# State space kernel: one product in four made by GpSimd, its C row sent through the bank of the B rows

## Chip, cores and metric

One core of a Trainium2 chip. The metric is the device time of one execution in microseconds (us).

## The reference

Two layers on tokens of (4, 512, 128): attention and a routed feed-forward, then a state space block and a second routed feed-forward, each with a layer norm ahead and a residual behind. The change touches the state space block alone. Cut to what matters:

```python
x_gate, x_in = split(x @ W_in)                 # (4, 512, 256) each
x_in  = conv4(silu(x_gate) * x_in) + conv_b    # depthwise, causal
delta = softplus(x @ W_delta + b_delta)
Bm, Cm = x @ W_B, x @ W_C                      # (4, 512, 16)
A = -exp(A_log)                                # (256, 16)
# over time t, for each of 256 channels and 16 states n:
h = exp(delta_t * A) * h + (delta_t * x_t) * b_t
y_t = sum over n of c_t[n] * h[:, n]
y = y + D * x_in ;  out = y @ W_out
```

## The kernel before

`state_space` works on 4 batches (b) of 512 tokens. The 256 channels are two halves of 128 partitions, so a tile of both halves is 128 x 1024 float32. The outer loop on every engine runs over `N_STEPS` = 64 steps, i = 16 b + n, one for each batch and state n. What a step does:

- TensorE (`spread_b`, `spread_c`) copies row n of B and of C to all 128 partitions by a matmul with a picking matrix. B rows go to the bank `p_b`, C rows to the bank `p_c`, one bank each. The B row is spread up to `B_LEAD` = 6 steps ahead, after the product of step i (L1533 to L1535); it waits until the row before it was copied out.
- ScalarE (`copy_b`, L1389) copies the B row to SBUF (`b_all`, four slots), `COPY_LEAD` = 2 steps ahead, then makes the decay exp(rate x A) of step i in PSUM (L1421 to L1424, two activations). The decay has two slots, so it waits for the scan of step i-2. A turn of its loop is: copy_b(i+2), decay(i), then whatever `side` names for n.
- GpSimd (L1308 to L1316) makes the inflow, dx times B row, in four slots.
- VectorE runs the scan of step i (L1279), the pieces of `side` for n, and then `see(i-1)`: state times the C row in `p_c` (L1262 to L1270, tile `seen`, two slots).
- TensorE waits for `seen(i)`, spreads the C row of i+1, does its own piece of preparation (`PE_SIDE`), and adds `seen` times `W_out` to `p_out` (L1529 to L1532: "the product" below, four matmuls in the records), then the B row for i+6.

During the steps of batch b the next batch is prepared. By n, on TensorE: 0 transposes, 1 B/C projection, 2 and 3 gate halves, 4 and 5 delta halves, 6 and 7 x halves, 8 to 11 the convolution (two of four taps at a time). On ScalarE: 3 and 4 copy the transposed tokens and B/C, 5 and 6 copy the gate halves and run silu (with a table load), 7 and 8 delta, 10 softplus as Exp and Ln (`softs`, table loads), 12 and 14 the convolved halves. On VectorE: 3 to 5 splitting B/C into three bfloat16 parts, 8 and 9 gate times x, 11 the rate. At n = 2 ScalarE copies out the result of the batch before, at n = 12 TensorE turns it back, at n = 14 VectorE adds the residual. The last batch has no preparation.

All order is written out by hand: each engine works through its own list in order, with semaphore waits between them. No DMA takes part in these loops.

Of the kernel before, what the change touches and what calls it, by code (L numbers as in the profile page):

```python
# [12 lines left out]
ALU = mybir.AluOpType  # L13
# [14 lines left out]
AHEAD = 4  # L28
QUAD = 32
# [1055 lines left out]
def state_space(nc, x_sb, C):  # L1085
# [4 lines left out]
    with ExitStack() as ctx:  # L1090
# [23 lines left out]
        state, seen = sb("state", [P, 3, HALVES, S]), sb("seen", [P, 2, HALVES, S])  # L1114
# [17 lines left out]
        b_psum, b_ready, c_psum = sem("b_psum"), sem("b_ready"), sem("c_psum")  # L1132
        decay_ready, inflow_ready = sem("decay_ready"), sem("inflow_ready")
        state_ready, seen_ready, out_psum = sem("state_ready"), sem("seen_ready"), sem("out_psum")
        outT_ready, x_done = sem("outT_ready"), sem("x_done")
# [3 lines left out]
        B_LEAD, COPY_LEAD = 6, 2  # L1139

# [49 lines left out]
        def _(dve):  # L1190
# [65 lines left out]
            normalise(nc.vector, 1)  # L1256
# [4 lines left out]
            def see(i):  # L1261

                dve.wait_ge(state_ready, i + 1)
                dve.wait_ge(c_psum, i + 1)
                if i >= 2:

                    dve.wait_ge(out_psum, (i - 2) // DS + 1 + i - 1)
                nc.vector.tensor_tensor(seen[:, i % 2, :, :], state[:, i % 3, :, :],  # L1268
                                        p_c[:].rearrange("p (o t) -> p o t", o=1)
                                        .broadcast_to([P, HALVES, S]), ALU.mult).then_inc(seen_ready, 1)  # L1270

            for i in range(N_STEPS):
# [3 lines left out]
                if i >= 3:  # L1276
                    dve.wait_ge(seen_ready, i - 2)

                nc.vector.tensor_tensor_scan(state[:, i % 3, :, :].rearrange("p h t -> p (h t)"),  # L1279
# [8 lines left out]
                if i:  # L1288
                    see(i - 1)
# [4 lines left out]
        def _(pool):  # L1294
# [6 lines left out]

            for half in range(HALVES):
# [5 lines left out]
            for i in range(N_STEPS):  # L1308
                b, n = divmod(i, DS)
                k = i % AHEAD  # L1310
                pool.wait_ge(b_ready, i + 1)
# [8 lines left out]
                if n == DS - 1 and b + 1 < B:  # L1320
                    drive(b + 1)

        @block.scalar
        def _(act):
# [11 lines left out]
            def bc_first(b):  # L1336
                full("bc", 0, b)
                if b >= 2:
                    act.wait_ge(c_psum, DS * (b - 1))
# [49 lines left out]
            def copy_b(i):  # L1389
                act.wait_ge(b_psum, i + 1)  # L1390
                if i >= AHEAD:
                    act.wait_ge(inflow_ready, i - AHEAD + 1)
                nc.scalar.copy(b_all[:, i % AHEAD, :], p_b[:]).then_inc(b_ready, 1)  # L1393
# [39 lines left out]
        def _(pe):  # L1433
# [40 lines left out]
            def spread_b(i):  # L1474

                b, n = divmod(i, DS)
                if n == 0:
                    pe.wait_ge(bc_ready, b + 1)
                if i:
                    pe.wait_ge(b_ready, i)  # L1480
                mm(p_b[:], state_rows[rows, n, :], bc[rows, b % 2, :], start=True, stop=True).then_inc(b_psum, 1)  # L1481
# [6 lines left out]

            for job, half in PREPARE[:-HALVES]:
# [5 lines left out]
            spread_b(0)  # L1495
            spread_c(0)
            spread_b(1)
            spread_b(2)
            spread_b(3)
            spread = 4  # L1500
            for i in range(N_STEPS):
# [27 lines left out]
                for half in range(HALVES):  # L1529
                    last = mm(p_out[:], w_out[:, half, :], seen[:, i % 2, half, :], start=False,  # L1530
                              stop=(n == DS - 1 and half == HALVES - 1))
                last.then_inc(out_psum, 1)  # L1532
                while spread < min(i + B_LEAD + 1, N_STEPS):  # L1533
                    spread_b(spread)
# [84 lines left out]
```

## Time and profile before

| | us |
|---|---|
| median of 3 runs | 815.79 |
| lowest, highest | 809.83, 818.36 |
| the profiled execution | 816.75 |
| its span, first to last instruction | 814.9 |
| state space stage in it, from the first scan to the last residual | 395.25 to 645.15 |

Busy in that execution, as a share of the span: TensorE matmuls 75%, VectorE 68%, ScalarE 47%, GpSimd 43%, weight loads 47%. The mean granted TensorE clock is 0.908. The shares are means over stages: attention, feed-forward, state space and feed-forward have different limits, so what counts for this change is read in the state space stage. In a timeline, the distance from the start of one instruction to the start of the next on its engine is what it costs there, as neighbours overlap a little.

### The profile page before, as it was taken

The numbers are of one execution on the slowest core, as the hardware profiler recorded it, in microseconds if no ns is written. First come the engines' busy times: TensorE is split into PE (matmuls) and PEld (weight loads), VectorE is DVE, ScalarE is ACT, GpSimd is POOL, SyncE is SP. The second block draws the span as 40 slices with busy tenths as digits, with TensorE's granted clock in tenths as the row PEclk, the third lists the DMA queues.
The fourth block names the chain that finished last, engine by engine and source line by source line (L and its number), as shares of the span: only waits on it lengthen the run. The fifth ranks groups of instructions, "written<-read, shape, count | busy, mean of one in ns | idle before, by whom it ended". The sixth has DMA issues, their size and how long they took to land. (4 is left out here: it accounts for less than half of the span.)

```text
span 814.9 us, 11234 instructions
## 1 busy us (share of the span) xinstructions
PE 609.2 (75%) x3741; PEld 382.0 (47%) x3741; DVE 554.2 (68%) x902; ACT 383.8 (47%) x722; POOL 349.6 (43%) x247
## 2 busy tenths in 40 slices
PE   2379999999985568847478889889876564988880
PEld 1136556565543567733123333333332263877770
DVE  7476686766623654434699999999999766544443
ACT  3024665655553133326369568568555212433332
POOL 6112040220000057732658668666675002777771
PEclk9998999999997579977779999999999955999996
DMA  3713031130000711220000000000000070111125
GB/s 91 231 35 127 3 117 42 40 120 4 3 1 1 284 30 45 49 78 0 0 0 1 0 1 0 0 0 1 0 1 0 13 271 16 43 45 47 46 46 164
DMA packets 34525, 40.69 MB, mean 50 GB/s; under 512 B 3888, under 2 KB 29808, under 8 KB 34352
## 3 DMA queue, kind: packets, MB, share of 16 engines
q1 hardware_dynamic: 29632, 30.74, 11.5%
q0 software_dynamic: 4608, 9.19, 4.2%
q8 instruction: 24, 0.39, 0.2%
q10 hardware_dynamic: 240, 0.20, 0.1%
q14 instruction: 21, 0.17, 0.1%
HBM read 20.12 MB, written 7.21 MB: 34 GB/s over the span
## 5 line engine op out<-in xcount | busy, mean ns | idle before, releaser
L1314 POOL TENSOR_TENSOR m_inflow<-m_dx,m_b_all 128x1024 f32<-128x1024 f32 x64 | 149.8, 2358 | 58.7 <-ACT m_b_all L1393 58.4
L1279 DVE TENSOR_TENSOR_SCAN m_state<-m_decay,m_inflow 128x1024 f32<-128x1024 f32 x64 | 145.9, 2280 | 11.1 <-ACT m_decay L1422 7.3
L978 POOL DMA_INDIRECT f_xs<-f_tokens,f_token x62 | 66.4, 1070 | 193.1 <-DVE f_token L859 174.9
L342 DVE TENSOR_REDUCE a_row_max<-a_mx 128x2 f32<-128x256 f32 (+3 forms) x128 | 102.4, 820 | 48.5 <-PE a_mx L627 48.0
L482 ACT ACTIVATE a_probs<-a_st 128x512 f32<-128x512 f32 x160 | 91.8, 596 | 78.6 <-PE a_st L599 76.3
L1530 PE MATMUL m_out<-m_seen,pack_later_f 128*128 128x512 f32 x256 | 125.0, 612 | 0.0
L1422 ACT ACTIVATE m_decay<-m_rate,m_a_neg 128x511 f32<-128x511 f32 x128 | 83.5, 689 | 3.4 <-DVE m_state L1279 3.4
L992 POOL DMA_INDIRECT f_pair_y<-f_y,f_pair x62 | 68.9, 1111 | 31.3 <-ACT f_y L950 18.8
L625 PE MATMUL a_mx<-a_KA,a_QA 96*128 96x128 bf16 (+3 forms) x256 | 68.2, 320 | 17.5 <-DMA a_QA<-a_parts 13.3
L889 DVE TENSOR_TENSOR f_hid<-f_sg,f_p_u 128x384 f32<-128x384 f32 x62 | 34.4, 554 | 68.0 <-PE f_p_u L1055 68.0
L1268 DVE TENSOR_TENSOR m_seen<-m_state,m_c 128x1024 f32<-128x1024 f32 x64 | 76.8, 1200 | 0.7 <-PE m_c L1486 0.5
L1530 PEld LDWEIGHTS m_out<-m_seen,pack_later_f 128*128 128x128 f32 x256 | 49.7, 196 | 50.6 <-issue 49.2
L597 PE MATMUL a_st<-a_QA,a_KA 99*128 99x512 bf16 (+3 forms) x256 | 67.1, 307 | 7.3 <-ACT a_probs L482 7.1
L1393 ACT COPY m_b_all<-m_b 128x512 f32<-128x512 f32 x64 | 37.4, 584 | 69.6 <-PE m_b L1481 69.6
L882 DVE COPY f_w_now<-f_w_all 128x1152 f32 x62 | 48.2, 777 | 25.4 <-issue 16.2
L1486 PE MATMUL m_c<-m_bc,pack_later_bf 96*128 96x512 bf16 x64 | 25.1, 392 | 45.9 <-DVE m_seen L1268 45.6
L235 POOL TENSOR_TENSOR a_rest<-a_feat,a_parts 128x512 f32<-128x512 f32 x12 | 14.4, 1202 | 97.4 <-DVE a_parts L332 97.4
L1055 PE MATMUL f_p_g<-f_xsT,f_w_now 128*128 128x128 f32 x372 | 55.6, 288 | 0.0
L627 PE MATMUL a_mx<-pack_first_bf 128*128 128x128 bf16 x256 | 54.3, 231 | 0.0
L1055 PE MATMUL f_p_u<-f_xsT,f_w_now 128*128 128x128 f32 x372 | 53.9, 283 | 0.0
L1064 PE MATMUL f_p_y<-f_w_now,f_hid 128*128 128x128 f32 x372 | 52.8, 278 | 0.9 <-ACT f_y L950 0.9
L938 ACT COPY f_xsT<-f_p_turn 128x128 f32<-128x128 f32 x62 | 16.5, 266 | 72.2 <-PE f_p_turn L1044 72.2
(211 smaller groups left out, 1066.1 us busy)
## 6 DMA issues: line engine op xcount, KB each, us to landing
f_w_all<-in_f_w SPq DMA_DIRECT2D x16, 576.0 KB, 7.7
a_QA<-a_parts SPq DMA_DIRECT2D x44, 128.0 KB
a_KA<-a_parts SPq DMA_DIRECT2D x44, 128.0 KB
f_back<-f_pair_y SPq DMA_DIRECT2D x12, 256.0 KB, 4.3
f_tokens<-f_xn SPq DMA_DIRECT2D x8, 256.0 KB, 2.7
pack_later_bf<-in_later_bf SPq DMA_DIRECT2D x1, 1056.0 KB, 8.6
x_sb<-in_x SPq DMA_DIRECT2D x4, 256.0 KB, 4.5
out<-x_sb SPq DMA_DIRECT2D x4, 256.0 KB, 2.4
```

What stands on the lines that cost most here:

```text
L342: nc.vector.reduce_max(row_max[:, q % 2, r, 2 * p:2 * p + 2], mx[:, m % 2, :, 0:P * (r + 1)], AX_X).then_inc(mx_read, 1)
L482: nc.scalar.activation(dst, src, ACT.Exp).then_inc(exp_done, 1)
L597: mm(out, KA[0:ROWS + 3, b % 2, h, j * P:(j + 1) * P], QA[0:ROWS + 3, b % 2, h, j * P:S], start=True, stop=False)
L625: mm(mx[:, m % 2, a, 0:P * (r + 1)], QA[0:ROWS, b % 2, h, tiles[r]], KA[0:ROWS, b % 2, h, 0:P * (r + 1)], start=True, stop=False)
L978: nc.gpsimd.indirect_dma_start(xs[:, s % RING, :], None, tokens, bass.IndirectOffsetOnAxis(ap=token[:, s:s + 1], axis=0)).then_inc(xs_in[s ...
L992: nc.gpsimd.indirect_dma_start(pair_y, bass.IndirectOffsetOnAxis(ap=pair[:, s:s + 1], axis=0), y[:, s % RING, :], None).then_inc(y_out[s % ...
L1055: last = mm(to[:, k, c:c + P], w_now[:, r, w0 + c:w0 + c + P], xsT[:, k, :], start=True, stop=True)
L1268: nc.vector.tensor_tensor(seen[:, i % 2, :, :], state[:, i % 3, :, :], p_c[:].rearrange("p (o t) -> p o t", o=1) .broadcast_to([P, HALVES, ...
L1279: nc.vector.tensor_tensor_scan(state[:, i % 3, :, :].rearrange("p h t -> p (h t)"), decay[:, i % 2, :, :].rearrange("p h t -> p (h t)"), i ...
L1314: nc.gpsimd.tensor_tensor(inflow[:, k, :, :], dx[:, b % 2, :, :], b_all[:, k, :] .rearrange("p (o t) -> p o t", o=1) .broadcast_to([P, HAL ...
L1422: last = nc.scalar.activation(decay[:, i % 2, half, 1:], rate[:, b % 2, half, 1:], ACT.Exp, scale=a_neg[:, half, n:n + 1])
L1530: last = mm(p_out[:], w_out[:, half, :], seen[:, i % 2, half, :], start=False, stop=(n == DS - 1 and half == HALVES - 1))
```

## The change

VectorE's product of state and C is made by GpSimd at every step with i mod 4 = 1 (16 of 64). GpSimd can't read PSUM, so the C row of such a step is spread into the bank `p_b`, in turn with the B rows (`ROWS_SPREAD`: after the B row of the same step), and ScalarE copies it to SBUF (`c_all`, two slots), directly after the B row in `copy_b`. GpSimd makes the product of step i right before the inflow of step i+4. TensorE adds the product of a pool step i-1 after that of step i, and only then spreads further rows; its rule for how far ahead it spreads is as before, in steps. The state gets four slots in place of three. The second `see` in the diff is GpSimd's; `spread_row` takes the place of `spread_b` on TensorE. One thing more: VectorE's `normalise` of batch 1 moves from behind the clearing of the decay's first column to ahead of `rates(0)`.

```diff
+STATES = 4
-        state, seen = sb("state", [P, 3, HALVES, S]), sb("seen", [P, 2, HALVES, S])
+        state, seen = sb("state", [P, STATES, HALVES, S]), sb("seen", [P, 2, HALVES, S])
+        c_all, seen_pool = sb("c_all", [P, 2, S]), sb("seen_pool", [P, HALVES, S])
...
+        def on_pool(i):
+            return i % 4 == 1
...
+        ROWS_SPREAD = []
+        for i in range(N_STEPS):
+            ROWS_SPREAD += [("b", i)] + ([("c", i)] if on_pool(i) else [])
...
+            normalise(nc.vector, 1)
             dve.wait_ge(consts_ready, 4)
             rates(0)
             dve.wait_ge(xc_ready, HALVES)
             nc.vector.memset(decay[:, :, :, 0:1], 0.0).then_inc(zeros_ready, 1)
-            normalise(nc.vector, 1)
...
-                if i:
+                if i and not on_pool(i - 1):
                     see(i - 1)
...
+            def see(i):
+
+                k = pool_steps(i)
+                pool.wait_ge(state_ready, i + 1)
+                pool.wait_ge(row_ready, row_turn("c", i) + 1)
+                if k:
+                    pool.wait_ge(out_psum, out_after([j for j in range(i) if on_pool(j)][-1]))
+                nc.gpsimd.tensor_tensor(seen_pool[:], state[:, i % STATES, :, :],
+                                        c_all[:, k % 2, :].rearrange("p (o t) -> p o t", o=1)
+                                        .broadcast_to([P, HALVES, S]), ALU.mult).then_inc(seen_pool_ready, 1)
...
+                if i >= AHEAD and on_pool(i - AHEAD):
+                    see(i - AHEAD)
+                pool.wait_ge(row_ready, row_turn("b", i) + 1)
...
             def copy_b(i):
-                act.wait_ge(b_psum, i + 1)
+                act.wait_ge(row_psum, row_turn("b", i) + 1)
...
+                if on_pool(i):
+                    copy_c(i)
+
+            def copy_c(i):
+                act.wait_ge(row_psum, row_turn("c", i) + 1)
+                if pool_steps(i) >= 2:
+                    act.wait_ge(seen_pool_ready, pool_steps(i) - 1)
+                nc.scalar.copy(c_all[:, pool_steps(i) % 2, :], p_b[:]).then_inc(row_ready, 1)
...
-            def spread_b(i):
...
+            def spread_row(turn):
+
+                kind, i = ROWS_SPREAD[turn]
...
+                if turn:
+                    pe.wait_ge(row_ready, turn)
+                row = n if kind == "b" else DS + n
+                mm(p_b[:], state_rows[rows, row, :], bc[rows, b % 2, :], start=True, stop=True).then_inc(row_psum, 1)
...
-                pe.wait_ge(seen_ready, i + 1)
-                if i + 1 < N_STEPS:
-                    spread_c(i + 1)
+                if not on_pool(i):
+                    pe.wait_ge(*read_by(i))
+                    following = i + 2 if on_pool(i + 1) else i + 1
+                    if following < N_STEPS:
+                        spread_c(following)
...
+                if not on_pool(i):
+                    product(i, seen[:, (i - pool_steps(i)) % 2, :, :])
+                    if i and on_pool(i - 1):
+                        pe.wait_ge(*read_by(i - 1))
+                        product(i - 1, seen_pool)
+                while spread < len(ROWS_SPREAD) and ROWS_SPREAD[spread][1] <= i + B_LEAD:
+                    spread_row(spread)
                     spread += 1
```

## Rows read from the trace of the kernel before

**Rows 1.** Busy time by stretch: start:end and length, busy us of each engine, clock
```profile
core 0: us, PE busy (x) PEld busy (x) DVE busy (x) ACT busy (x) POOL busy (x), PEclk, DMA share, GB/s
...
440.00:501.00 61.00, 52.14 (x137) 21.38 (x135) 58.83 (x41) 43.64 (x68) 43.44 (x22) 1.00 0.00 0
...
600.00:640.00 40.00, 27.14 (x72) 10.23 (x71) 39.84 (x25) 17.47 (x29) 20.79 (x9) 1.00 0.00 0
```
**Rows 2.** Groups by line: busy us, mean ns of one, then idle before
```profile
L1268 DVE TENSOR_TENSOR m_seen<-m_state,m_c 128x1024 f32<-128x1024 f32 x64 | 76.8, 1200 | 0.7 <-PE m_c L1486 0.5
...
L1314 POOL TENSOR_TENSOR m_inflow<-m_dx,m_b_all 128x1024 f32<-128x1024 f32 x64 | 149.8, 2358 | 58.7 <-ACT m_b_all L1393 58.4
```
**Rows 3.** Timeline of the last batch: start, length, engine, line, operation
```profile
604.92 1.19 DVE L1268 TENSOR_TENSOR m_seen<-m_state,m_c 128x1024 f32<-128x1024 f32 x1
...
606.04 2.28 DVE L1279 TENSOR_TENSOR_SCAN m_state<-m_decay,m_inflow 128x1024 f32<-128x1024 f32 x1
...
606.40 1.88 PE L1530 MATMUL m_out<-m_seen,pack_later_f 128*128 128x512 f32 x4
...
608.12 0.38 PE L1481 MATMUL m_b<-m_bc,pack_later_bf 96*128 96x512 bf16 x1
608.24 1.19 DVE L1268 TENSOR_TENSOR m_seen<-m_state,m_c 128x1024 f32<-128x1024 f32 x1
...
609.02 1.30 ACT L1422 ACTIVATE m_decay<-m_rate,m_a_neg 128x511 f32<-128x511 f32 x2
...
612.66 2.28 DVE L1279 TENSOR_TENSOR_SCAN m_state<-m_decay,m_inflow 128x1024 f32<-128x1024 f32 x1
```
**Rows 4.** Timeline of the first batch, steps 10 to 14
```profile
449.71 1.21 DVE L1268 TENSOR_TENSOR m_seen<-m_state,m_c 128x1024 f32<-128x1024 f32 x1
...
454.64 0.38 PE L1481 MATMUL m_b<-m_bc,pack_later_bf 96*128 96x512 bf16 x1
...
459.41 1.31 ACT L1422 ACTIVATE m_decay<-m_rate,m_a_neg 128x511 f32<-128x511 f32 x2
...
460.80 2.29 DVE L1279 TENSOR_TENSOR_SCAN m_state<-m_decay,m_inflow 128x1024 f32<-128x1024 f32 x1
...
463.01 1.20 DVE L1268 TENSOR_TENSOR m_seen<-m_state,m_c 128x1024 f32<-128x1024 f32 x1
```
**Rows 5.** Timeline of the second batch, steps 2 to 6
```profile
477.97 1.21 DVE L1268 TENSOR_TENSOR m_seen<-m_state,m_c 128x1024 f32<-128x1024 f32 x1
...
482.04 0.38 PE L1481 MATMUL m_b<-m_bc,pack_later_bf 96*128 96x512 bf16 x1
...
489.35 1.30 ACT L1422 ACTIVATE m_decay<-m_rate,m_a_neg 128x511 f32<-128x511 f32 x2
...
490.74 2.29 DVE L1279 TENSOR_TENSOR_SCAN m_state<-m_decay,m_inflow 128x1024 f32<-128x1024 f32 x1
...
492.94 1.20 DVE L1268 TENSOR_TENSOR m_seen<-m_state,m_c 128x1024 f32<-128x1024 f32 x1
```
**Rows 6.** Timeline of the second batch, steps 10 and 11
```profile
504.91 1.30 ACT L1422 ACTIVATE m_decay<-m_rate,m_a_neg 128x511 f32<-128x511 f32 x2
...
506.30 2.29 DVE L1279 TENSOR_TENSOR_SCAN m_state<-m_decay,m_inflow 128x1024 f32<-128x1024 f32 x1 [1.03 <-POOL m_inflow L1314]
...
510.17 1.21 DVE L1268 TENSOR_TENSOR m_seen<-m_state,m_c 128x1024 f32<-128x1024 f32 x1
```
**Rows 7.** Timeline of the start, before the first scan
```profile
388.24 7.09 DVE L1185 TENSOR_SCALAR m_xn<-x_sb,m_mv,m_rstd 128x128 f32<-128x128 f32 x3
...
388.90 0.59 ACT L1393 COPY m_b_all<-m_b 128x512 f32<-128x512 f32 x1 [0.48 <-PE m_b L1481]
...
390.04 0.59 ACT L1393 COPY m_b_all<-m_b 128x512 f32<-128x512 f32 x1 [0.56 <-PE m_b L1481]
...
391.94 1.30 ACT L1422 ACTIVATE m_decay<-m_rate,m_a_neg 128x511 f32<-128x511 f32 x2
```
**Rows 8.** Matmul time by stretch: start:end, length, busy, granted clock
```profile
424.00:428.00 4.00, 4.00 (x9) 0.67 0.00 0
```
**Rows 9.** Timeline of TensorE in the first batch, the product of step 3
```profile
423.18 3.57 PE L1530 MATMUL m_out<-m_seen,pack_later_f 128*128 128x512 f32 x4
```

More of the change, by code:

```diff
@@ L1261, in see @@
             def see(i):
+                k = i - pool_steps(i)
                 dve.wait_ge(state_ready, i + 1)
[L1264 to L1268, printed above, removed]
+                dve.wait_ge(c_psum, k + 1)
+                if k >= 2:
+                    earlier = [j for j in range(i) if not on_pool(j)][-2]
+                    dve.wait_ge(out_psum, out_after(earlier))
+                nc.vector.tensor_tensor(seen[:, k % 2, :, :], state[:, i % STATES, :, :],
                                         p_c[:].rearrange("p (o t) -> p o t", o=1)
@@ L1275, in _ @@
                 dve.wait_ge(decay_ready, i + 1)
-                if i >= 3:
-                    dve.wait_ge(seen_ready, i - 2)
-                nc.vector.tensor_tensor_scan(state[:, i % 3, :, :].rearrange("p h t -> p (h t)"),
+                if i >= STATES:
+                    dve.wait_ge(*read_by(i - STATES))
+                nc.vector.tensor_tensor_scan(state[:, i % STATES, :, :].rearrange("p h t -> p (h t)"),
                                              decay[:, i % 2, :, :].rearrange("p h t -> p (h t)"),
@@ L1321, in _ @@
                     drive(b + 1)
+            for i in range(N_STEPS - AHEAD, N_STEPS):
+                if on_pool(i):
+                    see(i)
         @block.scalar
@@ L1487, in spread_c, with product @@
                    start=True, stop=True).then_inc(c_psum, 1)
+            def product(i, seen_of):
+                for half in range(HALVES):
+                    last = mm(p_out[:], w_out[:, half, :], seen_of[:, half, :], start=False,
+                              stop=(i % DS == DS - 1 and half == HALVES - 1))
+                last.then_inc(out_psum, 1)
             for job, half in PREPARE[:-HALVES]:
@@ L1494, in _ @@
                 convolve(half, 0, 0, DC)
-            spread_b(0)
+            spread_row(0)
             spread_c(0)
[L1497 to L1500, printed above, removed]
+            spread = 1
+            while spread < row_turn("b", 4):
+                spread_row(spread)
+                spread += 1
             for i in range(N_STEPS):
@@ L1528, in _ @@
                     project("back", 0, b - 1)
[L1529 to L1534, printed above, removed]
+                if not on_pool(i):
+                    product(i, seen[:, (i - pool_steps(i)) % 2, :, :])
+                    if i and on_pool(i - 1):
+                        pe.wait_ge(*read_by(i - 1))
+                        product(i - 1, seen_pool)
+                while spread < len(ROWS_SPREAD) and ROWS_SPREAD[spread][1] <= i + B_LEAD:
+                    spread_row(spread)
                     spread += 1
```

27 lines of the change are left out of this document (20 added, 7 removed).

## Prediction

> **What bounds the kernel now.** I read the busy time by stretch first. In the state space stage, between 440 and 640 us, VectorE is at work 58.83 of 61 us, TensorE 52.14, ScalarE 43.64, GpSimd 43.44; in the last batch VectorE works 39.84 of 40 us [rows 1]. The groups by line come next: a product of state and C takes 1200 ns on VectorE, and GpSimd needs 2358 ns for an operation of the same shape [rows 2]; a scan takes 2.28 us [rows 3]. So VectorE looks like the bound, and taking 16 of its 64 products away looks like a sure gain. The timeline decides whether it is, and there the reader should measure from one see() to the scan four steps on.
>
> In the last batch, where nothing is prepared, see(i) starts at 604.92, its product with W_out at 606.40, the B row for step i+6 at 608.12, its decay at 609.02, done 1.39 later, at 610.4; the scan that reads this decay starts at 612.66 [rows 3]. The chain VectorE, TensorE, ScalarE, VectorE has 2.25 us to spare there, and VectorE is the bound: scan to see 2.20, see to scan 1.12, 3.31 a step, 13.24 for four.
>
> In the three other batches the same chain also carries the preparation of the next batch, and it has nothing to spare. I cut a batch at the see() of steps 2, 6, 10 and 14. Convolution stretch (10 to 14): see(10) at 449.71, B row 454.64, decay(15) at 459.41, scan(15) at 460.80, exactly 1.39 behind the decay, see(14) at 463.01: 13.30 us [rows 4]. Gate stretch (2 to 6): see(2) 477.97, B row 482.04, decay(7) 489.35 after the silu and its table loads, scan(7) 490.74, again 1.39 behind, see(6) 492.94: 14.97 us [rows 5]. Softplus stretch (6 to 10): decay(11) at 504.91 behind Exp, Ln and two table loads, scan(11) at 506.30, 1.39 behind, see(10) 510.17 [rows 6], 17.23 us after see(6); the record names GpSimd as its releaser, but the inflow it reads was made long before, the decay was late. In these three stretches VectorE's high share hides that each one ends with a scan that starts the moment ScalarE is ready. Only the turn of the batch (14 to 2, 463.01 to 477.97, 14.96 us) is VectorE's.
>
> **The change part by part.**
> (a) VectorE loses 16 see() of 1.12 us each [rows 3], 17.9 us. This is worth something only where VectorE is the bound.
> (b) TensorE's order. At a step i with i mod 4 = 2 it now makes product(i) and product(i-1), and only then the B row for i+6. A product holds TensorE from its start to the next row for 1.72 us (606.40 to 608.12) [rows 3]. So in every group of four this B row, and the decay of step i+4 behind it, come 1.72 us later after their see(). At the pool step itself nothing is waited for, but the row spread there was not the late one.
> (c) The C row in the stream. At i mod 4 = 3, TensorE puts the B row and then the C row of step i+6 into one bank. It must wait until ScalarE has copied the B row, ScalarE must wait for the C row, copy it, and only then starts the decay of i+4. Two copies that take turns with TensorE like this start 1.14 us apart (388.90 and 390.04) [rows 7]; ends: 0.48, the issue step of a copy, if the row were ready, which one bank forbids, and about 2 if TensorE is busy. I take 1.1. Queued behind ScalarE's wait are that decay and the preparation; behind TensorE's wait are the next p_c row, a projection or convolution, and a product. That C row is spread for the step which four steps later stands at decay(3), (7), (11), (15), the very scans that are tight above.
> (d) So (b) and (c) are on one path, 1.72 + 1.1 = 2.8 us per tight stretch, and the see() that VectorE saves there is no help, since it then waits for ScalarE longer. Tight stretches: softplus 3, convolution 3, gate 2 (the first batch's belongs to the start): 8 x 2.8 = 22.4.
> (e) Less what waits on that way absorb, an estimate from walking the timeline forward by the rows' distances: 0.4 before the copy of gate, 0.2 before the first x half, and 0.58 of the residual on VectorE in the convolution stretch of later batches, 2 x 0.4 + 3 x 0.2 + 2 x 0.58 = 2.6.
> (f) The turn (14 to 2): see to B row 3.20, second product 1.72, next step's C row, product and B row 2.16, copy and C row 1.6 with 0.3 for the result's copy, then on TensorE the skip product, the transposes and product(0), and on ScalarE decay(4) and the B/C cast for which VectorE waits: 16.1 against 14.96, so 1.2, twice: 2.4.
> (g) The last batch: the loop of four steps without preparation is 3.20 + 1.72 + 2.16 + 0.90 (row to decay) + 1.1 + 1.39 + 2.20 = 12.7, against 13.24 now [rows 3]. 0.6 a group, less a second product at the very end: -1.0 in all. Even here half of the saving goes.
> (h) The start: normalise of batch 1 moves into VectorE's wait for the softplus. It ran from 388.24 to 395.3 beside GpSimd and scan(0) began behind it; decay(0), issued at 391.94, would have let it start 1.39 later, at 393.3 [rows 7]. copy_c(1) now stands ahead of that decay, 1.14, so 394.5: 0.8 gained. By see(6) it is 1.4.
> (i) GpSimd: in a batch its 43.44 us grow by 4 x 2.36 to 53 of at least 61 [rows 1, 2], and see(i) sits right before inflow(i+4), which is needed three steps later; hidden, 2.36 if that cover goes. The fourth state buffer relaxes a wait that costs nothing now. Scans and see() keep 2.28 and 1.19 us beside a busy GpSimd [rows 3], so I add nothing for the neighbour.
>
> Sum: 22.4 - 2.6 + 2.4 - 1.0 - 1.4 = +19.8 us. The profiled execution took 816.75 us (span 814.9), so 836.5; the median of the runs shown is 0.96 lower, so **835.6 us**.
>
> **Rivals.**
> *VectorE is the bound after all.* Place: every step. Price: 16 x 1.12 + 0.8 = 18.7 saved, 797 us. For it: its share of 96% and more in [rows 1]. Against it: the scans that start 1.39 behind their decay [rows 4 to 6]. It holds if the B row at steps 2 mod 4 isn't late, that is if the chain had over 2.8 us to spare as in rows 3 less 1.1. Chance 0.07. The Trainium skill (Perfetto Trace Analysis, Identifying the Most-Contended Engine) says to find the engine with the highest occupancy and to optimise that one first; by it VectorE is the place to save and the time would be this 797. The trace agrees on who is busiest and, in three stretches of four, not on who is waited for.
> *Only one of the two additions reaches the path.* If TensorE is early enough that the second product hides, 8 x 1.1 less the absorbed and the start: +4, 821; if the C row hides and the product does not, +10, 826. For it: TensorE has pauses. Chance 0.09.
> *TensorE's clock falls in the new pauses.* Behind each C row TensorE stands up to 3 us (while the softplus runs). After such a pause in this trace the granted clock was 0.67 over 424 to 428 us, so partly at the 1.2 GHz level, and a product took 3.57 instead of 1.88 us [rows 8, 9]. At 8 such places, 1.7 each: up to +13.6, 845 to 850. Against it: from 440 us on the clock stays 1.00 [rows 1]. Chance 0.13. The Trainium skill (TensorE: Matmul & The Clock Gate, Part 1) says that the gate throttles by default and that activity releases it; by that these pauses speak against the change, and the trace agrees at the one place named.
> *The forecast*, chance 0.71.
>
> **How the numbers follow.** About 1%, 8 us, is what a measurement of this kernel can tell from no change. Faster by over 1%: 0.07, the first rival. Within 1%: 0.06, the low part of the second. Slower: 0.87. The range leaves out the first rival and the far end of the third: 822 (one addition hidden) to 848 (the clock falling nearly everywhere).
>
> **What would show it.** After: VectorE's busy time 18 us less and its idle time before the scan some 35 us more, put down to m_decay or m_inflow. From see(2) to see(6) about 17.3 us instead of 14.97, see(6) to see(10) 19.8 instead of 17.2, see(10) to see(14) 16.1 instead of 13.3; in the last batch 12.7 for four steps, not 12.1. Two copies of m_b 1.1 us apart in each group, with 2 to 3 us of TensorE idle before the C row where gates or softs run. I am wrong if the scans of steps 3 mod 4 follow their predecessor by 2.20 us in the first three batches: then VectorE was the bound. A misjudged size would show as stretches that grow by 1.1 or 1.7 alone; a clock below 1.00 after 440 us would show the third rival.

## The result, and the profile after

| | before | after |
|---|---|---|
| median of 4 runs each, us | 816.89 | 847.2 |
| lowest, highest | 809.83, 818.36 | 846.06, 849.96 |
| the profiled execution, its span | 816.75, 814.9 | 846.06, 844.2 |
| first scan, last residual | 395.25, 645.15 | 394.42, 677.52 |
| mean granted clock of TensorE | 0.908 | 0.886 |

The ratio, worked out from the single runs, is 1.0396, with a 95% interval of 1.0343 to 1.045 (the two medians alone give 1.0371): the changed kernel is slower. In the two profiled executions the state space stage, from first scan to last residual, grew from 249.9 to 283.1 us, by 33.2; the rest was 3.9 us shorter.

The busy times by stretch of the changed kernel, the columns as in [rows 1]:

```profile
440.00:501.00 61.00, 48.06 (x115) 20.07 (x114) 45.45 (x30) 36.74 (x58) 44.04 (x20) 0.92 0.00 0
...
600.00:640.00 40.00, 33.08 (x85) 13.32 (x83) 34.41 (x21) 22.21 (x39) 33.47 (x15) 0.96 0.00 1
```

VectorE is at work 45.45 of 61 us, not 58.83, so it is no longer even nearly full, and the stage is slower. One more number has changed: the granted clock is 0.92 and 0.96, where before it was 1.00 [rows 1]. Next the groups by line of the changed kernel:

```profile
L1320 DVE TENSOR_TENSOR_SCAN m_state<-m_decay,m_inflow 128x1024 f32<-128x1024 f32 x64 | 146.1, 2285 | 53.3 <-ACT m_decay L1487 39.8 <-issue 13.4
...
L1559 PE MATMUL m_out<-m_seen,pack_later_f 128*128 128x512 f32 x192 | 104.2, 670 | 0.0
L1309 DVE TENSOR_TENSOR m_seen<-m_state,m_c 128x1024 f32<-128x1024 f32 x48 | 58.0, 1208 | 5.5 <-PE m_c L1553 4.3 <-issue 1.0
...
L1350 POOL TENSOR_TENSOR m_seen_pool<-m_state,m_c_all 128x1024 f32<-128x1024 f32 x16 | 37.6, 2350 | 1.8 <-DVE m_state L1320 1.8
```

The 64 products of [rows 2] became 48, 18.8 us less for VectorE, and ahead of the scans it now stands idle for 53.3 us, 39.8 of them put down to the decay. GpSimd's 16 products took 2350 ns each, as the inflow does. One number has no place in my forecast: a matmul of the product with W_out takes 670 ns in the mean; in the run with its own step, below, the same matmul takes 606.

The timeline of TensorE in the gate stretch of the second batch of the changed kernel shows where that comes from:

```profile
484.52 0.38 PE L1548 MATMUL m_b<-m_bc,pack_later_bf 96*128 96x512 bf16 x1
488.05 0.60 PE L1553 MATMUL m_c<-m_bc,pack_later_bf 96*128 96x512 bf16 x1 [3.16 <-DVE m_seen L1309]
488.44 1.92 PE L1523 MATMUL m_misc<-m_xnT,pack_later_f 128*128 128x512 f32 x2
490.15 2.57 PE L1559 MATMUL m_out<-m_seen,pack_later_f 128*128 128x512 f32 x4
492.55 1.88 PE L1559 MATMUL m_out<-m_seen_pool,pack_later_f 128*128 128x512 f32 x4
494.27 0.38 PE L1548 MATMUL m_b<-m_bc,pack_later_bf 96*128 96x512 bf16 x1
```

At the pool step TensorE has nothing to wait for, so it runs ahead, and then it stands 3.16 us until see(2) of VectorE is done. The same wait stood at 1.22 us before the change; between 440 and 600 us no wait for a see() was over 1.50 us then. Behind the pause the C row takes 0.60 in place of 0.38, the projection 1.92 in place of 1.02, the product 2.57 in place of 1.88. The windows of the changed kernel around it:

```profile
484.00:488.00 4.00, 0.90 (x3) 0.10 (x1) 1.82 (x3) 3.82 (x7) 3.48 (x2) 1.00 0.00 0
488.00:494.30 6.30, 6.25 (x12) 2.79 (x13) 6.22 (x5) 0.58 (x1) 1.18 (x1) 0.73 0.01 3
494.30:500.00 5.70, 3.47 (x11) 1.41 (x10) 4.19 (x3) 5.11 (x7) 4.65 (x3) 1.00 0.00 0
```

TensorE works 0.90 of 4 us, then its clock is 0.73 of full speed, so partly at the 1.2 GHz level, and then 1.00 again. Measured from the start of see(2), the B row comes 7.48 us later (486.79 to 494.27), where it was 4.07 before [rows 5]. Of these 3.41 us, 1.72 are the second product, as I had priced it. The other 1.69 are the slow clock: from the start of the C row to that of the projection it is 0.16 longer than in the same place of the kernel before, from there to the product 0.85, and from there to the next instruction 0.68.

### The profile page after: what moved, and what is told of

Read it like the earlier page. It is cut to its first block and busy times, and to the rows that moved or that the text cites. A ratio compares the mean times of both kernels' runs of the same rounds, so it can differ in the third digit from the quotient of the medians.

```text
span 844.2 us, 11264 instructions
## 1 busy us (share of the span) xinstructions
PE 627.3 (74%) x3741; PEld 389.5 (46%) x3741; DVE 530.5 (63%) x886; ACT 391.2 (46%) x738; POOL 385.6 (46%) x263
## 5 line engine op out<-in xcount | busy, mean ns | idle before, releaser
L1320 DVE TENSOR_TENSOR_SCAN m_state<-m_decay,m_inflow 128x1024 f32<-128x1024 f32 x64 | 146.1, 2285 | 53.3 <-ACT m_decay L1487 39.8
L1559 PE MATMUL m_out<-m_seen,pack_later_f 128*128 128x512 f32 x192 | 104.2, 670 | 0.0
L1559 PEld LDWEIGHTS m_out<-m_seen,pack_later_f 128*128 128x128 f32 x192 | 41.4, 218 | 46.0 <-issue 44.6
L1309 DVE TENSOR_TENSOR m_seen<-m_state,m_c 128x1024 f32<-128x1024 f32 x48 | 58.0, 1208 | 5.5 <-PE m_c L1553 4.3
L1548 PE MATMUL m_b<-m_bc,pack_later_bf 96*128 96x512 bf16 x80 | 31.9, 398 | 30.4 <-ACT m_b_all L1450 29.1
L1056 PEld LDWEIGHTS f_p_g<-f_xsT,f_w_now 128*128 128x128 f32 x372 | 49.4, 202 | 0.7
```

The lines of the kernel that those rows point to most:

```text
L1056: last = mm(to[:, k, c:c + P], w_now[:, r, w0 + c:w0 + c + P], xsT[:, k, :], start=True, stop=True)
L1320: nc.vector.tensor_tensor_scan(state[:, i % STATES, :, :].rearrange("p h t -> p (h t)"), decay[:, i % 2, :, :].rearrange("p h t -> p (h t) ...
L1559: last = mm(p_out[:], w_out[:, half, :], seen_of[:, half, :], start=False, stop=(i % DS == DS - 1 and half == HALVES - 1))
```

## The stretches against the forecast

This table is worked out from the starts of see() in each profile. The four middle columns are the second batch (the turn is 14 to 2, gate 2 to 6, softplus 6 to 10, convolution 10 to 14), the next one the three first stretches of the last batch, then the whole stage. Ratios are to the kernel before, run on the same chip.

| | ratio | turn | gate | softplus | conv. | last batch | stage |
|---|---|---|---|---|---|---|---|
| before | | 14.96 | 14.97 | 17.23 | 13.86 | 13.25, 13.25, 13.25 | 249.9 |
| forecast | 1.024 | 16.1 | 17.3 | 19.8 | 16.1 | 12.7 each | 270.5 |
| after | 1.0396 | 17.77 | 19.01 | 19.31 | 16.11 | 14.57, 12.68, 14.32 | 283.1 |
| e1 late product only | 1.0526 | 17.21 | 17.95 | 20.27 | 17.22 | 15.29, 13.25, 14.14 | 292.4 |
| e2 C rows only | 1.0157 | 15.51 | 16.03 | 19.02 | 14.87 | 13.60, 13.25, 13.25 | 263.1 |
| e3 normalise only | 0.9981 | 14.96 | 14.97 | 17.21 | 13.86 | 13.25, 13.25, 13.25 | 248.8 |
| e4 rows first | 1.0409 | 19.00 | 18.38 | 21.61 | 16.08 | 14.44, 12.68, 14.26 | 286.5 |
| e5 own step | 1.0073 | 15.80 | 16.15 | 19.03 | 14.36 | 12.64, 12.68, 12.12 | 257.0 |
| e6 C row behind | 1.0531 | 18.28 | 17.83 | 22.73 | 16.71 | 13.53, 14.27, 13.26 | 292.4 |
| e7 pauses filled | 1.041 | 16.07 | 17.32 | 21.95 | 16.08 | 12.91, 13.54, 12.63 | 276.1 |
| e8 own step, C row behind | 1.0081 | 20.16 | 14.98 | 18.91 | 13.29 | 13.08, 13.82, 12.12 | 257.6 |
| e9 behind the C row | 1.0306 | 16.07 | 17.30 | 22.10 | 15.46 | 12.90, 12.68, 12.64 | 279.4 |
| e10 last batch, own step | 0.9939 | 14.97 | 14.97 | 17.21 | 13.87 | 12.35, 12.68, 12.11 | 245.9 |
| e11 last batch, late | 0.9973 | 14.97 | 14.97 | 17.21 | 13.87 | 12.35, 12.68, 12.63 | 249.6 |
| e12 more pauses filled | 1.0387 | 16.06 | 17.32 | 20.59 | 17.78 | 12.90, 13.54, 12.64 | 281.5 |

The forecast's stage is 249.9 + 19.8 + 0.8, since 0.8 of the gain was to fall ahead of the first scan; 12.6 us are missing. They lie in few places: up to see(6) of the first batch 2.5, two turns 1.67 each, two gate stretches 1.7 and 1.5, and 5.3 from the last see(14) of the third batch to the end; the softplus stretches are each 0.5 shorter than forecast, the convolution ones exact. 2.5 + 3.3 + 3.2 + 5.3 - 1.5 = 12.8.

## Experiments

**The parts alone.** e1 is the kernel before with TensorE's order alone, all products still made by VectorE:

```diff
-                for half in range(HALVES):
-                    last = mm(p_out[:], w_out[:, half, :], seen[:, i % 2, half, :], start=False, ...)
-                last.then_inc(out_psum, 1)
+                for j in [] if late(i) else [i, i - 1] if late(i - 1) and i else [i]:
+                    for half in range(HALVES):
+                        last = mm(p_out[:], w_out[:, half, :], seen[:, j % 3, half, :], start=False, ...)
+                    last.then_inc(out_psum, 1)
```

> The kernel before with one thing of the change: TensorE makes the product of a step with i mod 4 = 1 behind that of the next step, and VectorE still makes all 64 products of state and C (with a third slot for them). Path theory (the second product stands ahead of a B row that was already the last to arrive): each of the 8 tight stretches grows by 1.7 us less what waits absorb, about +11 us, and up to 5 more if TensorE's clock falls in the new pauses: 828 to 833. Rival (the loss comes from GpSimd: its slower product or its nearness to VectorE): no change, 817.

Measured: 1.0526 (1.0472 to 1.058), 857 us, far over all that was expected. TensorE in the gate stretch of its second batch:

```profile
492.55 0.39 PE L1501 MATMUL m_c<-m_bc,pack_later_bf 96*128 96x512 bf16 x1 [2.94 <-DVE m_seen L1283]
492.77 1.07 PE L1473 MATMUL m_misc<-m_xnT,pack_later_f 128*128 128x512 f32 x2
493.63 5.29 PE L1546 MATMUL m_out<-m_seen,pack_later_f 128*128 128x512 f32 x8
498.76 0.38 PE L1496 MATMUL m_b<-m_bc,pack_later_bf 96*128 96x512 bf16 x1
```

The two products take 5.29 us where eight such matmuls take 3.60 elsewhere (635.25 in e10, below), again behind a pause, of 2.94 us. The four stretches grew by 2.3, 3.0, 3.0 and 3.4 us: one product (1.72), and 0.5 to 1.7 for the clock. In the softplus and convolution stretches of the first and third batch the growth is 4.1 to 4.3 us. The granted clock is 0.89 over 440 to 600 us and 0.87 over 600 to 640, where the changed kernel has 0.93 and 0.96, so this order alone loses more to the clock than the whole change does. There is no GpSimd product here at all, so a late GpSimd is not the cause.

e2 is the kernel before with the C rows of steps 1 mod 4 also sent through `p_b` and copied by ScalarE, read by nobody; e3 is the kernel before with `normalise(nc.vector, 1)` moved ahead of `rates(0)`.

```diff
                 nc.scalar.copy(b_all[:, i % AHEAD, :], p_b[:]).then_inc(b_ready, 1)
+                if i % 4 == 1:
+                    act.wait_ge(b_psum, row_turn("c", i) + 1)
+                    nc.scalar.copy(c_all[:, i // 4 % 2, :], p_b[:]).then_inc(b_ready, 1)
```

> The kernel before with the other thing alone: a C row of every fourth step also goes through the bank of the B rows and ScalarE copies it, right behind the B row; nobody reads the copy, VectorE makes all products. Path theory: 1.1 us in each of the 8 tight stretches, less the 1.2 absorbed by the residual, about +8 us, 825, more if the clock falls behind the new wait of TensorE. Rival (GpSimd is the cause): 817, no change.

> The kernel before with the normalise of batch 1 moved ahead of the rate, as in the change, and nothing else. Both theories: the first scan starts 1.39 us behind its decay, at 393.3 instead of 395.25, and everything behind it 1.9 us earlier: 815, a change of -0.2%, at the edge of what can be told.

Measured: e2 1.0157 (1.0096 to 1.0219), 8 to 18 us where 8 was expected, with the clock at 1.00 from 440 to 640 us; its gate stretch grew by 1.06. e3 0.9981 (0.9954 to 1.0009), 1.5 us, which this measurement can't tell from nothing.

**The order taken out of the change.** e4 takes the three lines of the late product, as they are, from ahead of the `while` to behind it; e5, shown here, makes each GpSimd product in its own step, behind the rows.

```diff
                 if not on_pool(i):
                     product(i, seen[:, (i - pool_steps(i)) % 2, :, :])
-                    if i and on_pool(i - 1):
-                        pe.wait_ge(*read_by(i - 1))
-                        product(i - 1, seen_pool)
                 while spread < len(ROWS_SPREAD) and ROWS_SPREAD[spread][1] <= i + B_LEAD:
                     spread_row(spread)
                     spread += 1
+                if on_pool(i):
+                    pe.wait_ge(*read_by(i))
+                    product(i, seen_pool)
```

> The changed kernel, but TensorE spreads its rows ahead of the product of the pool step and not behind it. Path theory: the B row at steps 2 mod 4 comes 1.72 us earlier in the gate and softplus stretches (5 of them), which shrink by about 1.7 each; in the convolution stretches TensorE is busy throughout, so the product only moves and nothing is won; the turns gain up to 1.7: -9 to -14 us, 833 to 838. Rival (GpSimd is the cause): unchanged, 847.

> The changed kernel, but TensorE makes the product of a pool step in that step itself, behind its B row, where it stood idle for up to 3 us before the see() of the next step. GpSimd's product ends about 4.7 us behind the start of its scan, the see() of the next step about 5.6, so the product of 1.7 us reaches over that by 0.8. Path theory: 0.9 us or more is won in every group of four, also in the convolution stretches, and TensorE has fewer long pauses, so its clock falls less: 16 x 0.9 = 14, with the clock up to 20: 827 to 833. Rival (GpSimd is the cause): unchanged or slower, as its product is waited for earlier: 847 to 852.

Measured: e4 1.0409 (1.0349 to 1.0468), nothing won where 9 to 14 us were expected; e5 1.0073 (1.0042 to 1.0103), 819.3 us, more than the 827 to 833 that were hoped for, and 0.0323 of the time under the changed kernel, or 26 us. With the C rows (0.0157), less the moved normalise (0.0019), e5 would stand at 1.0138 if VectorE's 16 products were worth nothing; by that they are worth 0.0065, about 5 us. The intervals of the three runs are as wide as this figure; the stages of the profiles say the same (263.1 less 1.1 less 257.0 is 5.0). In e5 the longest wait of TensorE between 440 and 600 us is 2.37 us, and the two products sit apart:

```profile
477.40 1.88 PE L1556 MATMUL m_out<-m_seen_pool,pack_later_f 128*128 128x512 f32 x4
480.72 0.39 PE L1550 MATMUL m_c<-m_bc,pack_later_bf 96*128 96x512 bf16 x1 [1.44 <-DVE m_seen L1306]
480.95 1.02 PE L1520 MATMUL m_misc<-m_xnT,pack_later_f 128*128 128x512 f32 x2
481.81 1.88 PE L1556 MATMUL m_out<-m_seen,pack_later_f 128*128 128x512 f32 x4
483.53 0.38 PE L1545 MATMUL m_b<-m_bc,pack_later_bf 96*128 96x512 bf16 x1
```

That is the gate stretch of e5's second batch: pause 1.44, all at full clock.

Why e4 wins nothing is to be seen in its softplus stretch. TensorE and ScalarE there:

```profile
508.11 0.61 PE L1553 MATMUL m_c<-m_bc,pack_later_bf 96*128 96x512 bf16 x1 [0.96 <-DVE m_seen L1309]
...
508.66 2.08 PE L1523 MATMUL m_misc<-m_xnT,pack_later_f 128*128 128x512 f32 x2
...
510.53 3.62 PE L1559 MATMUL m_out<-m_seen,pack_later_f 128*128 128x512 f32 x4
513.94 0.52 PE L1548 MATMUL m_b<-m_bc,pack_later_bf 96*128 96x512 bf16 x1
```

The gate stretch is 0.6 us shorter, but the slow clock now falls on this projection (2.08 for 1.02) and product (3.62 for 1.88), 2.8 us on the path, which the changed kernel didn't pay in this stretch. VectorE's rate is slower too, 2.47 us for 1.20 (why, the last section shows). 2.8 + 1.27, less the 1.72 that the new order saves, is 2.35, and the stretch grew by 2.30.

**The C row moved.** e6 copies the C row behind the decay and spreads it one step of TensorE later; e8 does so on top of e5.

```diff
-                if on_pool(i):
-                    copy_c(i)
...
                 last.then_inc(decay_ready, 1)
+                if i + COPY_LEAD < N_STEPS and on_pool(i + COPY_LEAD):
+                    copy_c(i + COPY_LEAD)
```

> The changed kernel, but ScalarE copies the C row behind the decay of its step and not ahead of it, and TensorE spreads that row one step later, so neither waits for the other ahead of the decay. Path theory: 1.1 us less in each of the 8 tight stretches and in the turns, and no long pause of TensorE behind the softplus and the silu, so the clock holds there: -9 to -14 us, 833 to 838. Rival (GpSimd is the cause): unchanged, 847.

> The changed kernel with the two mendings together: the product of a pool step in its own step, and the C row behind the decay. Path theory: what the change put on the path is gone but for 0.8 us of the product in tight stretches, and VectorE's saving counts in the last batch (4 x 1.1) and the turns: between 810 and 822, level with the kernel before. Rival (GpSimd is the cause): still over 840.

Measured: e6 1.0531 (1.0467 to 1.0594), e8 1.0081 (1.0058 to 1.0105). e6 went the other way than expected, 8 us slower than the changed kernel by the medians (855.7 against 847.2) and 11 by the ratios; like e4 it pays in the softplus stretch, 22.73 us, with a projection of 2.07, a product of 3.36 and a rate of 2.79. e8, 818.9 us, lies in the range expected for it. e8 equals e5 in the sum, but not in its parts: gate 14.98 and convolution 13.29 are 1.17 and 1.07 shorter than e5's and no longer than before the change, so there the copy ahead of the decay did cost its 1.1; the turn gives it back, 20.16 in place of 15.80, and 18.93 in the next batch. In the first of these turns TensorE waits 1.79 us for GpSimd's product, and the two products behind take 3.78 and 2.70 in place of 1.88, 2.7 of the 4.4 us. How e6's loss divides between clock, rate and waits stays open.

**The product further back.** e9 moves it two steps, behind the C row of the stream.

```diff
+                if i % 4 == 3 and n < DS - 1:
+                    pe.wait_ge(*read_by(i - 2))
+                    product(i - 2, seen_pool)
```

> The changed kernel, but the product of a pool step 1, 5 or 9 of a batch comes two steps later, behind the C row of the stream (that of step 13 stays where it is, since the batch's result closes there). TensorE still doesn't wait at the pool step, so it runs ahead there as in the changed kernel. First theory (the second product stretches the way from see(2) to the C row, and the clock's loss is a consequence of it): about 1.7 us less in each of the six softplus and gate to convolution stretches, 834 to 837, and less still if the clock comes back. Second theory (the loss is in the pauses in which TensorE waits for the see() behind a pool step, and in the clock that falls behind them): the pauses stay, the granted clock stays below 0.95 between 440 and 600, and the time stays at 843 to 850. Third (only the product in its own step helps, whatever the reason): over 843 with the clock at 1.00.

Measured: 1.0306 (1.0262 to 1.035), 840.9 us, between the theories. The gate stretch is 1.7 shorter than in the changed kernel, as the first theory has it; but the pause ahead of it is still there, 3.15 us, the product behind it takes 3.49 us, and the granted clock is 0.90 between 440 and 600 us, as the second has it. The softplus stretch is longer, 22.10 for 19.31, and 2.13 of that is the rate, which takes 3.33 us here. So neither theory accounts for the time by itself.

**The clock by itself.** e7 is the changed kernel with matmuls of zero weights that add nothing to `p_out`, put into TensorE's pauses: 10 ahead of its wait for see(2), 7 ahead of see(14), 8 and 10 ahead of the C rows of steps 9 and 13, 7 to 12 in the last batch. e12 adds 6 ahead of the delta half of step 5 and 4 ahead of see(6).

```diff
+                if on_pool(i - 1):
+                    add_nothing({2: 10, 14: 7}.get(n, 0) if b + 1 < B else 12 if i == N_STEPS - 2 else 7)
                 if not on_pool(i):
                     pe.wait_ge(*read_by(i))
```

> The changed kernel with matmuls of zero weights added to the sum in TensorE's pauses (7 to 12 of 0.22 us, ahead of the wait for see() at steps 2 mod 4 and ahead of the C row at steps 3 and 7), so that only the clock changes. Theory of the clock: the fall to 1.2 GHz adds some 10 us to the changed kernel (products of 3.1 to 3.6 us instead of 1.88 at some 10 places), so granted clock 1.00 through the stage and 836 to 839. Rival (the falls lie beside the path): 847.

> The changed kernel with the zero-weight matmuls of the run named warm, which add nothing to the result, and two more groups of them: six ahead of the delta half of step 5 and four ahead of the wait for see(6). In the profile of the first such run the turn, the gate and the convolution stretch took 16.07, 17.32 and 16.08 us (my forecast for the change at full clock: 16.1, 17.3, 16.1), but the softplus stretch 21.95, with a projection of 2.08 in place of 1.02 and a product of 2.34 in place of 1.88 behind two short pauses at steps 5 and 6. Theory (the change's loss beyond my sum is the clock): with these pauses filled the softplus stretch takes 19.3 to 20.0 us, the clock is 1.00 from 440 to 600 us, the stage ends near 663 and the kernel takes 1.021 to 1.028 of the time before, 832 to 838 us. Rival (the zero matmuls cost what they give, or the clock falls somewhere else instead): the softplus stretch stays over 21 us and the ratio at 1.035 to 1.045.

TensorE in the gate stretch of e7's second batch:

```profile
483.25 0.39 PE L1561 MATMUL m_c<-m_bc,pack_later_bf 96*128 96x512 bf16 x1 [1.00 <-DVE m_seen L1312]
483.48 1.02 PE L1526 MATMUL m_misc<-m_xnT,pack_later_f 128*128 128x512 f32 x2
484.34 1.88 PE L1567 MATMUL m_out<-m_seen,pack_later_f 128*128 128x512 f32 x4
486.05 1.88 PE L1567 MATMUL m_out<-m_seen_pool,pack_later_f 128*128 128x512 f32 x4
487.77 0.38 PE L1551 MATMUL m_b<-m_bc,pack_later_bf 96*128 96x512 bf16 x1
```

With the pause cut to 1.00 us everything is at full clock, and from see(2) at 481.99 to the B row it is 5.78 us, 1.70 less than the 7.48 of the changed kernel. Turn, gate and convolution stretch, 16.07, 17.32 and 16.08, are the forecast's 16.1, 17.3 and 16.1 to 0.03 us. At the places where the 12.6 us of the changed kernel lay, e7's profile has them back: up to see(6) of the first batch it stands at 0.2 under the forecast, in the turns and gate stretches at 0.0, from the last see(14) of the third batch to the end at 0.9 over, 0.7 us in place of 2.5 + 3.3 + 3.2 + 5.3 = 14.3. The softplus stretches are 0.8, 2.2 and 2.3 over the forecast instead.

This profile is of e7's fastest execution, 838.89 us with a mean clock of 0.913, inside the theory's 836 to 839 (its clock between 440 and 600 us is 0.98, not 1.00). The three others took 841.08, 848.08 and 848.23, with 0.908, 0.899 and 0.898. As a whole the kernel gained next to nothing: 1.041 (1.0339 to 1.0481) and, with more pauses filled, 1.0387 (1.0351 to 1.0422). e12 missed its theory's 1.021 to 1.028, and its softplus stretch, 20.59, the 19.3 to 20.0; its rival had the ratio right. Its profile shows what took the gain. In the softplus stretch no matmul was slow ahead of 527 us, but VectorE's rate took twice as long as in the changed kernel. First e12's timeline there, then the changed kernel's:

```profile
525.49 2.29 DVE L1323 TENSOR_TENSOR_SCAN m_state<-m_decay,m_inflow 128x1024 f32<-128x1024 f32 x1 [4.22 <-issue]
...
527.70 2.47 DVE L1270 TENSOR_TENSOR m_rate<-m_rate,m_soft 128x1024 f32<-128x1024 f32 x1
...
530.09 1.21 DVE L1312 TENSOR_TENSOR m_seen<-m_state,m_c 128x1024 f32<-128x1024 f32 x1
...
531.35 0.39 PE L1561 MATMUL m_c<-m_bc,pack_later_bf 96*128 96x512 bf16 x1 [3.38 <-DVE m_seen L1312]
531.58 2.58 PE L1536 MATMUL m_misc<-m_xi,m_taps 128*128 128x512 f32 x4
...
533.96 2.92 PE L1567 MATMUL m_out<-m_seen,pack_later_f 128*128 128x512 f32 x4
```

```profile
521.79 2.29 DVE L1320 TENSOR_TENSOR_SCAN m_state<-m_decay,m_inflow 128x1024 f32<-128x1024 f32 x1 [4.22 <-issue]
...
523.99 1.20 DVE L1267 TENSOR_TENSOR m_rate<-m_rate,m_soft 128x1024 f32<-128x1024 f32 x1
...
525.11 1.21 DVE L1309 TENSOR_TENSOR m_seen<-m_state,m_c 128x1024 f32<-128x1024 f32 x1
```

See(10) stands behind the rate and comes 1.27 us later (20.59 less 19.31 is 1.28). TensorE waits for it 3.38 us, its clock falls there, and the convolution stretch pays 17.78 in place of 16.11. So in e12 filled pauses give back 1.7 us in each of turn and gate, and lose 1.3 and 1.7 behind a rate that fell beside GpSimd. In e7 the same wait, 3.38 us at 522.52, was followed by a convolution and products of 1.88, so the second of these losses doesn't come with every such wait.

**In the last batch alone.** e10 and e11 have GpSimd's products only where nothing is prepared, e10 with the order of e5, e11 with that of the change; both move normalise.

```diff
-            return i % 4 == 1
+            return i % 4 == 1 and i >= N_STEPS - DS
```

> GpSimd's products only in the last batch (steps 49, 53, 57, 61), each product in its own step on TensorE, and normalise of batch 1 moved as in the change. If VectorE is the bound where nothing is prepared, the last batch takes 12.1 to 12.7 us for four steps in place of 13.24, three times, less the last steps: -1.5 to -3 us, and the normalise moved gives 1 to 2: the kernel takes 0.995 to 0.998 of the time before. If the own step only avoids a loss and wins nothing, 0.998 to 1.000. If GpSimd as the maker of the product is too late even there (2.36 against 1.20 us), the last batch grows and the ratio is over 1.000.

> The same, GpSimd's products in the last batch alone, but in the changed kernel's order, a pool step's product behind that of the step after it. My forecast for the last batch was 12.7 us for four steps and -1.0 in all; with the start 0.996 to 0.999. If TensorE's pauses before those see() lower its clock here too, as they did at 642, 656 and 669 us of the changed kernel (products of 3.4, 3.1 and 3.5 us in place of 1.88), the last batch ends 2 to 5 us later than in the run with the own step, and the ratio is 1.000 to 1.004.

Measured: e10 0.9939 (0.9913 to 0.9965), 809.0 us, 5 us less than the kernel before and a little more than expected; the interval is clear of 1, though the gain is under the 1% that the prediction took as the least to be told from no change. e11 0.9973 (0.995 to 0.9997), 811.5 us, so not the 1.000 to 1.004 that were expected with a falling clock. Of e10's 5.0 us some 1.5 may be normalise's, by e3. By the medians e10 is the fastest of all variants, but its interval and e11's overlap. TensorE at the end of the last batch, e10 and then e11:

```profile
635.03 0.39 PE L1550 MATMUL m_c<-m_bc,pack_later_bf 96*128 96x512 bf16 x1 [1.83 <-DVE m_seen L1306]
635.25 3.60 PE L1556 MATMUL m_out<-m_seen,pack_later_f 128*128 128x512 f32 x8
```

```profile
620.75 0.61 PE L1553 MATMUL m_c<-m_bc,pack_later_bf 96*128 96x512 bf16 x1 [2.15 <-DVE m_seen L1309]
621.15 3.62 PE L1559 MATMUL m_out<-m_seen,pack_later_f 128*128 128x512 f32 x4
...
624.57 2.94 PE L1559 MATMUL m_out<-m_seen_pool,pack_later_f 128*128 128x512 f32 x4
```

e11 pays 1.7 and 1.1 us behind a pause of 2.15, e10 nothing; their stages differ by 3.7 us, within the 2 to 5 expected. In both, the GpSimd product of four gives VectorE its time back: 12.1 to 12.7 us for four steps in place of 13.25.

## Why the prediction was wrong in size

The sign held, and so did the path by which the added work counts; the size did not: 847.2 against 835.6, a ratio of 1.0396 against 1.024 (835.6 / 815.79). By that ratio the time is 848.1, a hair outside the range of 822 to 848. By its steps:

(a) VectorE's 16 products were gone (18.8 us by its rows, 17.9 by mine) and bought little where ScalarE and TensorE set the pace. e5 against e2 and e3 puts them at about 5 us, by totals whose intervals are as wide and by stages that agree; I had 1.0 in the last batch and some 0.6 in the start.

(b) The second product's 1.72: met exactly, 492.55 to 494.27. Between the stages of e5 and the change lie 26.1 us (257.0 and 283.1). The forecast's stage, 270.5, parts them: 13.5 of them it had foreseen, and 12.6 lie beyond it.

(c) The C row, 1.1: two copies start 1.04 to 1.08 us apart in the changed kernel (once, in the first batch, 1.28), and e2 adds 1.06 in the gate stretch. Right. e2's whole cost, 0.0157 or 12.8 us, is over the 9 that eight stretches make; 2.2 of it is the rate, which takes 2.47 there and 1.74 before, three times.

(d), (e) Eight tight stretches at 2.8 less 2.6: the convolution stretches met 16.1, the gate ones at full clock met 17.3 (e7), the softplus ones were 19.3, 0.5 under, because the rate took 1.20 in the changed kernel and 1.74 before.

(f) The turn at full clock met 16.07 against 16.1 (e7), and in the change took 17.77.

(g) The last batch: 12.68 where the clock held, 14.57 and 14.32 where it didn't, and 8.08 us from the last see() to the residual in place of 4.77. I had -1.0 for it and it took +4.3. e11, with an undisturbed way into it, gives 0.9973 less e3's 0.9981, -0.7 us, which their intervals can't tell from nothing.

(h) The first scan was to be at 394.5, and was at 394.42. By see(6), though, the gain of 1.4 had become a loss of 1.1.

(i) GpSimd's product stayed hidden: e1 is slow without any of them, e5 nearly as fast as before with all. But "I add nothing for the neighbour" was wrong for one instruction, the rate. It helped the forecast here by luck: in the changed kernel the rate happened to start before GpSimd's inflow and took 1.20; at the 2.47 that it took in e4, e7 and e12, three softplus stretches would have been 3.8 us longer.

The step that failed is the clock: the sum has no term for it, on the strength of the 1.00 that [rows 1] show before the change, and the third rival, where it stood apart, had its place wrong. The runs showed 12.6 us for it. I had it right that the clock can fall behind a pause and that a fall costs 1.7 us [rows 8, 9], but looked for new pauses only behind the C row, where TensorE waits for ScalarE, and gave them 0.13. The product of 3.57 in [rows 9] stood behind a wait of 1.95 us for a see(), so the trace of before pointed at the other kind of pause:

```profile
422.09 0.39 PE L1486 MATMUL m_c<-m_bc,pack_later_bf 96*128 96x512 bf16 x1 [1.95 <-DVE m_seen L1268]
```

The pauses that I had looked for came, 2.2 to 2.7 us, and cost little: behind that of 2.69 a convolution took 3.31 for 1.88 beside a table load of ScalarE, and the softplus stretch was still no longer than forecast.

```profile
518.08 0.39 PE L1548 MATMUL m_b<-m_bc,pack_later_bf 96*128 96x512 bf16 x1 [2.69 <-ACT m_b_all L1450]
...
518.52 3.31 PE L1533 MATMUL m_misc<-m_xi,m_taps 128*128 128x512 f32 x4
```

The pauses that cost lie elsewhere, in front of the see() that follows a pool step, 1.7 to 3.4 us. TensorE has no wait at the pool step, so it does that step's work ahead of time, and the time it gained is standing idle ahead of see(i+1), with the C row, the projection and two products, all on the path, right behind. That follows from the diff: the `if not on_pool(i)` around the wait. I had written of it only that "at the pool step itself nothing is waited for". The forecast's sum and the third rival were set down as alternatives, but both counted, 12.6 us on top of 19.8.

The first rival, VectorE as the bound, is dead for the three prepared batches, and true in the last one: there e10 wins. The Trainium skill (Perfetto Trace Analysis, Identifying the Most-Contended Engine) would have the busiest engine relieved first. The trace agrees with that in the last batch alone, where VectorE's 39.84 of 40 us [rows 1] come without a scan that waits for its decay. The second rival, one addition alone on the path, fell: e2 and e1 each cost by themselves.

That the 12.6 us are the clock is shown place by place, by slow matmuls in the change and by e7, which at these places has all but 0.7 of 14.3 us back. It is not shown for the kernel's time as a whole: no run had the change's order at full clock throughout, and of e7's four executions two took 841.08 us or less and two were as slow as the change. In e12 and in e7's softplus stretch the fall moved to another place. Which part of e6's loss is clock is open too.

## What to carry to other kernels

Before work is taken from the busiest engine, look for instructions that start at a fixed distance behind another engine's: there the busy engine only waits, and only in stretches without such a chain (here the last batch) does relief pay. When an edit takes a wait away from TensorE, ask where it will stand instead: an engine that runs ahead collects its slack in one pause in front of the next wait, and what comes right behind that pause is on the path. Keep work spread over the steps, one product in each. Where pauses grow, a clock that falls is a term of the forecast's sum, and not only a case apart from it.

## What the runs showed of the hardware

In the changed kernel TensorE's granted clock fell behind pauses of 1.7 to 3.4 us, inside a stretch in which it works 48.06 of 61 us: 0.73 over 488 to 494.3 us, with full speed on both sides. One fall cost mostly 1.2 to 1.7 us. Not every such pause did it: one of 2.23 us (499.88 in the change) and those of 3.38 in e7 and at 529.74 in e4 were followed by full speed, one of 1.71 in the change (542.47) by a product of 3.58, one of 2.15 in e11 by one of 3.62. In e4's softplus stretch above the matmuls were slow behind a pause of 0.96, with longer ones of 1.59 and 1.46 in the 8 us ahead of it. So a slow product can't be foretold from the pause ahead of it alone. The Trainium skill (TensorE: Matmul & The Clock Gate, HAM oscillation — how this bites in real kernels) describes a kernel whose waits in each turn let the clock fall again and again; the trace agrees in that falls come again batch after batch, with waits on other engines in place of its transfers.

The rate, VectorE's product of two SBUF tiles, took from 1.20 to 3.33 us in different kernels, by where it fell beside GpSimd. Here it is in e5 and then in the kernel before, each with the inflow that ran on GpSimd:

```profile
511.27 2.36 POOL L1365 TENSOR_TENSOR m_inflow<-m_dx,m_b_all 128x1024 f32<-128x1024 f32 x1 [1.50 <-ACT m_b_all L1447]
512.24 2.48 DVE L1264 TENSOR_TENSOR m_rate<-m_rate,m_soft 128x1024 f32<-128x1024 f32 x1
```

```profile
506.80 2.36 POOL L1314 TENSOR_TENSOR m_inflow<-m_dx,m_b_all 128x1024 f32<-128x1024 f32 x1 [0.77 <-ACT m_b_all L1393]
508.51 1.74 DVE L1228 TENSOR_TENSOR m_rate<-m_rate,m_soft 128x1024 f32<-128x1024 f32 x1
```

The first starts 1.39 us before the inflow is over and takes 2.48, the second 0.65 before and takes 1.74: both end 1.09 us behind it, as if the rate had done nothing until then. In the changed kernel it started 0.74 ahead of an inflow and took 1.20. So a shift of a few steps on GpSimd moved see(10) by 1.3 us. Three of normalise's four instructions took 7.09 us beside GpSimd [rows 7]; moved to where GpSimd was idle, all four took 1.11. Scans and see() kept their 2.28 and 1.2.

The Trainium skill (SBUF — State Buffer, Who interferes with whom) says that a VectorE instruction with two SBUF inputs contends with a GpSimd instruction that reads SBUF, and that one with at most one SBUF input, outside the modes that use two ports, does not. The rate agrees with the first, and see(), whose C row lies in PSUM, with the second. Normalise has one tensor input; the same section counts its kind, `tensor_scalar`, among the operations that can take the shared ports, and its time agrees with that.
